# A two-layer graph attention block: product 1 in another order, its hand-overs by halves

### What is the reference?

```python
def gat_layer(x, mask, W, a_src, a_dst, bias, concat):
    xl = (x @ W).reshape(B, N, H, F)                       # layer 1: product 1
    asrc = jnp.einsum('bnhf,hf->bnh', xl, a_src)
    adst = jnp.einsum('bnhf,hf->bnh', xl, a_dst)
    e = jax.nn.leaky_relu(asrc[:, :, None, :] + adst[:, None, :, :], NEG_SLOPE)
    e = jnp.where(mask[..., None], e, NEG_INF)
    attn = jax.nn.softmax(e, axis=1)
    out = jnp.einsum('bsdh,bshf->bdhf', attn, xl)
    ...
    return out + bias
mask = (adj > 0) | jnp.eye(N, dtype=bool)[None]
h = jax.nn.elu(gat_layer(x, mask, W1, att_src1, att_dst1, b1, concat=True))
h = gat_layer(h, mask, W2, att_src2, att_dst2, b2, concat=False)
x = _layernorm(x + h, axis=-1)
```

### What was edited?

The loop over the two banks moves outward: all six matmuls of the first bank, then all six of the second. The mask addition and the drain become two instructions each, one for each bank, and `xl_made`, `masked1_done` and `xl_done` count banks instead of graphs.

```diff
             def leaky1(g):
-                act.wait_ge(xl_done, g + 1)
+                act.wait_ge(xl_done, HG * (g + 1))
...
-            def xl_out(g):
-                nc.vector.tensor_tensor(xl[:, g % LR], ps_xl[:, :, 0:GW], bias1[:], ALU.add).then_inc(xl_done, 1)
+            def xl_out(g, j):
+                nc.vector.tensor_tensor(xl[:, g % LR, j], ps_xl[:, j, 0:GW], bias1[:, j], ALU.add).then_inc(xl_done, 1)
...
-            def mask_scores1(g):
-                source = ps_xl[:, :, HH * F:HH * F + HH].unsqueeze(3).broadcast_to([P, HG, HH, P])
-                every_head = mask[:, g % MR].unsqueeze(1).unsqueeze(1).broadcast_to([P, HG, HH, P])
-                dve.wait_ge(mask_done, g + 1)
-                dve.wait_ge(xl_made, g + 1)
-                nc.vector.tensor_tensor(masked1[:, g % 2].rearrange("p (j h) n -> p j h n", j=HG), source, every_head,
-                                        ALU.add).then_inc(masked1_done, 1)
+            def mask_scores1(g, j):
+                source = ps_xl[:, j, HH * F:HH * F + HH].unsqueeze(2).broadcast_to([P, HH, P])
+                every_head = mask[:, g % MR].unsqueeze(1).broadcast_to([P, HH, P])
+                if j == 0:
+                    dve.wait_ge(mask_done, g + 1)
+                dve.wait_ge(xl_made, HG * g + j + 1)
+                nc.vector.tensor_tensor(masked1[:, g % 2, j * HH:(j + 1) * HH], source, every_head, ALU.add).then_inc(masked1_done, 1)
...
-            def product1(x_part, w_part, first=False, final=False):
-                for j in range(HG):
-                    for c in range(KC):
-                        last = nc.tensor.matmul(ps_xl[:, j, 0:GW], x_part[:, c, :], w_part[:, c, j, :],
-                                                start=(first and c == 0), stop=(final and c == KC - 1))
-                return last
-
-            def product1_first(g):
-                if g == 0:
+            def product1(g, j):
+
+                if g == 0 and j == 0:
                     pe.wait_ge(w1_hi_first_ready, 1)
                     pe.wait_ge(w1_hi_ready, 2)
-                after(pe, xl_done, g)
+                if g > 0:
+                    pe.wait_ge(xl_done, HG * (g - 1) + j + 1)
                 pe.wait_ge(x_hi_done, g + 1)
-                product1(xT_hi[:, g % RING], w1_hi, first=True)
-
-            def product1_rest(g):
-                pe.wait_ge(x_lo_done, g + 1)
-                product1(xT_lo[:, g % RING], w1_hi)
-                if g == 0:
-                    pe.wait_ge(w1_ready, 2)
-                product1(xT_hi[:, g % RING], w1_lo, final=True).then_inc(xl_made, 1)
+                for x_part, w_part in ((xT_hi, w1_hi), (xT_lo, w1_hi), (xT_hi, w1_lo)):
+                    if x_part is xT_lo:
+                        pe.wait_ge(x_lo_done, g + 1)
+                    if w_part is w1_lo and g == 0 and j == 0:
+                        pe.wait_ge(w1_ready, 2)
+                    for c in range(KC):
+                        last = nc.tensor.matmul(ps_xl[:, j, 0:GW], x_part[:, g % RING, c, :], w_part[:, c, j, :],
+                                                start=(x_part is xT_hi and w_part is w1_hi and c == 0), stop=(w_part is w1_lo and c == KC - 1))
+                last.then_inc(xl_made, 1)
...
             def logits1(g):
                 after(pe, lrelu1_done, g)
-                pe.wait_ge(masked1_done, g + 1)
                 for h in range(H):
+                    if h % HH == 0:
+                        pe.wait_ge(masked1_done, HG * g + h // HH + 1)
                     last = nc.tensor.transpose(ps_z1[:, h, :], masked1[:, g % 2, h], ident[:])
                 last.then_inc(z1_made, 1)
```

More of the change, by code:

```diff
@@ L517, in step @@
                 if live(t - 1):
-                    xl_out(t - 1)
+                    for j in range(HG):
+                        xl_out(t - 1, j)
                 if t == 1:
@@ L539, in step @@
                 if live(t):
-                    mask_scores1(t)
+                    for j in range(HG):
+                        mask_scores1(t, j)
                 if (t - 9) % PAIR == PAIR - 1 and live(t - 9):
@@ L662, in step @@
                 if live(t):
-                    product1_first(t)
-                    product1_rest(t)
+                    for j in range(HG):
+                        product1(t, j)
                 if 0 <= t < 4:
```

### What did one profiled run look like?

The page is one execution under the profiler, slowest core; times in us unless marked ns, Lnnn a source line. Parts: engine busy times, 40 slices in busy tenths (PEclk is TensorE's granted clock), DMA queues, the critical chain, the costliest instruction groups (busy, mean ns, idle before and its releaser), DMA issues.

```text
span 369.6 us, 9296 instructions
## 1 busy us (share of the span) xinstructions
PE 357.2 (97%) x2882; PEld 349.8 (95%) x2882; DVE 318.7 (86%) x890; ACT 330.2 (89%) x1221; POOL 306.5 (83%) x623
## 2 busy tenths in 40 slices
PE   8979999999999999999999999999999999999982
PEld 8969999999999999999999999999999999999871
DVE  2986778988898999888999899899998988998885
ACT  2388999999999999999999999999999999999961
POOL 2859889888898899889899988988898888876961
PEclk9999999999999999999999999999999999999997
DMA  7631212233221332322123332312332211111112
GB/s 262 223 114 47 80 49 74 99 102 101 72 62 69 103 101 99 101 90 80 53 83 101 102 99 101 84 61 71 91 99 101 72 59 59 29 59 37 51 59 85
DMA packets 19856, 32.19 MB, mean 87 GB/s; under 512 B 2272, under 2 KB 6880, under 8 KB 19808
## 3 DMA queue, kind: packets, MB, share of 16 engines
q1 hardware_dynamic: 19104, 30.42, 25.7%
q10 hardware_dynamic: 704, 1.18, 0.9%
HBM read 23.20 MB, written 8.39 MB: 85 GB/s over the span
## 4 chain that ended last, share of the span: by engine, by line
PE 92%; DVE 4%; issue 1%; POOL 1%; ACT 1%; POOLq 0%; DVEq 0%
PE ps_xl L611 24%; PE ps_xl L586 24%; PE ps_u L636 15%; PE ps_pT L580 7%; PE ps_l L607 7%; PE ps_z L649 7%; PE ps_l L643 2%; PE ps_z L657 2%; PE ps_z L574 1%; PE ps_l L691 1%; DVE prod L423 1%; DVE masked L466 1%; DVE xl L441 0%; DVE resid L505 0%; POOL attn L263 0%
## 5 line engine op out<-in xcount | busy, mean ns | idle before, releaser
L277 POOL TENSOR_TENSOR hT_lo<-hT,hT_hi 128x256 fp32r<-128x256 f32 x128 | 94.2, 756 | 30.3 <-ACT hT_hi L347 29.8
L342 ACT ACTIVATE prob<-lrelu,negmax 128x128 f32<-128x128 f32 x256 | 103.1, 418 | 0.5 <-DVE negmax L482 0.5
L263 POOL TENSOR_SCALAR attn<-prob,rden 128x128 f32<-128x128 f32 x256 | 90.7, 372 | 6.1 <-DVE rden L498 4.1
L336 ACT ACTIVATE lrelu<-ps_z,xl 128x128 f32<-128x128 f32 x256 | 73.8, 380 | 3.7 <-PE ps_z L649 3.7
L636 PE MATMUL ps_u<-attn1T,xl 128*128 128x128 f32 x512 | 67.8, 275 | 0.1
L636 PEld LDWEIGHTS ps_u<-attn1T,xl 128*128 128x128 f32 x512 | 62.2, 192 | 0.4 <-DVE hT L477 0.4
L505 DVE SCALAR_TENSOR_TENSOR resid<-ps_l,rden,x_sb 128x256 f32<-128x256 f32 x64 | 31.0, 484 | 31.6 <-PE ps_l L607 31.4
L342 ACT ACTIVATION_READ_ACCUMULATOR prob<-lrelu,negmax 128x1 f32 x256 | 54.4, 213 | 0.0
L611 PE MATMUL ps_xl<-w_hi,hT_hi 128*128 128x258 f32 x256 | 53.2, 330 | 0.0
L251 POOL TENSOR_TENSOR xT_lo<-xT_sb,xT_hi 128x256 fp32r<-128x256 f32 x64 | 47.0, 734 | 3.4 <-DVE w_lo L555 3.1
L466 DVE TENSOR_TENSOR masked<-ps_xl,mask 128x512 f32<-128x512 f32 x64 | 42.4, 662 | 4.2 <-PE ps_xl L586 4.0
(11 more groups left out here) (67 smaller groups left out, 833.1 us busy)
## 6 DMA issues: line engine op xcount, KB each, us to landing
xT_sb<-in_xT_dram SPq DMA_DIRECT2D x32, 256.0 KB, 2.8
x_sb<-in_x_dram SPq DMA_DIRECT2D x32, 256.0 KB, 2.8
out_dram<-y_sb SPq DMA_DIRECT2D x32, 256.0 KB, 2.1
adj_sb<-in_adj_dram SPq DMA_DIRECT2D x32, 128.0 KB, 2.1
w1T<-in_W1T_dram SPq DMA_DIRECT2D x1, 512.0 KB, 3.9
w<-in_W_dram ACTq DMA_DIRECT2D x1, 512.0 KB, 5.6
w<-in_W_dram SPq DMA_DIRECT2D x1, 512.0 KB, 7.8
att_all<-in_att_b_dram ACTq DMA_DIRECT2D x1, 384.0 KB, 8.7
```

The costliest lines, as they stand in the source:

```text
L263: last = nc.gpsimd.tensor_scalar(attn1[:, g % 3, h], prob1[:, g % 2, h], rden1[:, g % 3, h:h + 1], 1.0, ALU.mult, ALU.mult)
L277: nc.gpsimd.tensor_tensor(hT_lo[:, g % 2, heads], hT[:, g % 2, heads], hT_hi[:, g % 2, heads].bitcast(F32), ALU.subtract).then_inc(h_lo_do ...
L336: last = nc.scalar.activation(lrelu1[:, g % 3, h], ps_z1[:, h, :], ACT.Prelu, bias=xl[:, g % LR, h // HH, target:target + 1], alpha=NEG_SLOPE)
L342: return nc.scalar.activation(prob1[:, b, h], lrelu1[:, g % 3, h], ACT.Exp, bias=negmax1[:, b, h:h + 1], accum_out=den1[:, b, h:h + 1])
```

### How fast was the old version?

| what | value |
| --- | --- |
| time, median of 3 (lowest to highest) | 371.46 us (370.16 to 371.72) |
| the profiled execution: time, span | 371.37 us, 369.6 us |
| TensorE matmuls busy | 357.2 us, 97% of the span |
| VectorE busy | 318.7 us, 86% |
| ScalarE busy | 330.2 us, 89% |
| GpSimd busy | 306.5 us, 83% |
| chain that ended last | TensorE 92%, VectorE 4% |

### Faster or slower?

New time over old: 1.0035, so close to no change.

The changed kernel takes 372.62 us (median of 10 runs, 371.38 to 373.11); the kernel before, measured beside it, takes 371.58 us (10 runs, 370.12 to 372.69). The ratio is 1.0035 with a 95% interval from 1.0018 to 1.0052: a small loss of 0.35%, clear of the scatter.

What follows compares the result with a forecast made beforehand. TensorE was taken to bound the kernel where the change acts. From 371.5 us, a net 0.7 in the fill (1.2 less 0.5) and 0.3 for TensorE's waits gave about 372.4 us, range 370.4 to 374.6.

Steps and rivals of the forecast that it cites:

- VectorE's second instructions in the fill: In the fill, splitting VectorE's mask addition and drain adds 0.3 us per graph, 1.2 us over four graphs.
- an early start on the first bank: In the fill, starting before the second bank is done gives back about 0.5 us, mainly in the first and fourth graph.
- TensorE's waits: Four more waits per graph for the low part of x cost 0 to 1.3 us over 64 graphs, taken as 0.3.
- TensorE bounds the steady part: Between 200 and 340 us TensorE is busy for all of the 140 us, VectorE for 126.18.
- the order of its matmuls does not change their pace: In product 1 the 12 matmuls and their columns stay, so the change takes nothing from TensorE; already met waits cost little.
- VectorE's added work fits into its idle time: In the steady part, 0.3 us more per graph fits into VectorE's 0.51 us idle before its residual; the step keeps its length.
- The loss was placed in the fill: Between 12 and 24.5 us the chain of waits runs mostly through VectorE; a net loss of 0.7 us was expected there.

### Why was the prediction right, and which of its steps failed?

The forecast of a small loss, 372.4 us, came out (372.62, ratio 1.0035), but for another reason than the one that carried its sum: 1.2 us for VectorE's second instructions in the fill, less 0.5 for an early start on the first bank, plus 0.3 for TensorE's waits. That the sum came out near the measured 1.04 us is luck, as none of the three terms has that size.

What held: TensorE bounds the steady part, the order of its matmuls does not change their pace, and VectorE's added work fits into its idle time. Between an early and a late graph the two kernels' profiled executions moved apart by 0.09 us only. The loss was placed in the fill, and there it is. The term for TensorE's additional waits, taken as 0.3 us, shows as no more than those 0.09 us.

What failed first: the fill's loss was put down to VectorE's second instructions, at 0.3 us per graph. It is not theirs. With the mask addition and the drain put back to whole instructions, in the fill alone or in all graphs, the kernel took 372.76 and 373.16 us, no less than the change; with only these instructions halved and TensorE's order left as it was it took 371.29, ratio 0.9998 to before. The price was too high because it was taken from two separate durations: two halves that follow each other overlap, and the split delays the next instruction by some 0.06 us (0.67 us behind the start of the drain in place of 0.61), 0.12 per graph.

What failed second: starting on the first bank early was to give back 0.5 us, mainly in the first and the fourth graph. In the first graph it did the opposite, and this is the main cause of the loss, 0.85 us. Product 1 of graph 0 needs the low part of the weights, which VectorE is still making. In the order by parts eight of the twelve matmuls can run before it and four follow; by banks four can run, and eight follow. With graph 0 alone put back to the order by parts, and the change kept for the other 63, the kernel took 371.35 us, ratio 0.9999 (0.9980 to 1.0018) to before: no loss that can be measured is left without this one graph. Between two executions that began alike, this kernel's and one of the changed kernel with matmuls put into a later idle time of TensorE, TensorE ended graph 0's product 0.53 us later by banks, VectorE went on 0.53 us later, and 0.85 us were lost when graph 2's maximum was taken (graphs are counted from 0); TensorE, which bounds everything after, was still 0.88 us behind in one of the last graphs. The diff shows it: the wait for the low part stands after four matmuls now. The prediction read how the steady step passes through product 1 and not what graph 0 waits for. In the fourth graph the early start came true and was worth nothing: with graph 0 alone by parts its mask addition began 0.38 us earlier than in the kernel before (21.24 against 21.62, in executions that began alike), and graph 2's maximum, taken behind it, began at 23.86 us against 23.84.

The growth from 0.53 to 0.85 us is argued, not shown by a run of its own: in the later execution one of VectorE's products with the layer 2 weights takes 0.95 us in place of 0.61. In the profile of before these products take 0.42 us where GpSimd stands still (19.66 to 20.4 us) and 0.60 to 0.95 us in most places where it is at work; one that starts just ahead of a GpSimd instruction (13.17 us) takes 0.42 too. The Trainium skill, "SBUF — State Buffer", section "Who interferes with whom", states that a VectorE instruction with two inputs in SBUF contends with a GpSimd instruction that reads SBUF; the trace agrees, with 0.42 against 0.95 us for the same instruction.

What the prediction had not seen at all is the second part of the loss: TensorE's granted clock. In the profiled execution it fell to one half (1.2 GHz) between 28 and 32 us, after an idle time of 1.78 us, and the work there took 4.39 us in place of 2.85, 1.54 us more. In an execution of the kernel before that began like this one it did not fall; the changed kernel was 0.81 us behind it ahead of the fall, and 0.81 and 1.54 make 2.35 of the 2.5 us between the two spans (368.6 and 371.1).

How much of the median this is, is argued and not shown. With six matmuls put into that idle time the kernel took 372.02 us, ratio 1.0017: no execution above 372.44 us, where five of ten of the changed kernel took 372.9 to 373.1. That points to about half of the loss. But the intervals of the two ratios overlap (1.0003 to 1.0031 and 1.0018 to 1.0052), and the one trace with these matmuls, in which the clock stayed at 2.4 GHz, began with slow matmuls; no trace that began so has the fall, filled or not. That the five executions all had the fall is inferred from their mean granted clock of 0.984 to 0.985, which is that of the one with a trace. By this measure the low clock goes with the order of graph 0: the mean is below 0.986 in 18 of 30 executions of the changed kernel and of the two with whole instructions on VectorE, in 10 of 66 of the kernel before, and in none of 23 of the two kernels that have the halves and graph 0 by parts.

Executions of one kernel differ in TensorE's pace from the start: 16 matmuls of two columns took 3.41 us in one execution of the kernel before and 1.93 in another. The Trainium skill, "TensorE: Matmul & The Clock Gate", section "What's actually happening", says that the gate's observation of the engine is free-running and does not reset when a kernel starts. The two executions are compatible with it, and no run here tests it.

What stays open: why the low clock is more frequent with graph 0 by banks. The length of the idle time ahead of the fall doesn't tell: in one execution of the kernel before it was 1.80 us and the clock stayed, and with VectorE's whole instructions in the fill it was 1.59 us and the clock fell. Two of the twelve executions with graph 0 by parts took 373.0 and 373.2 us, at a mean clock of 0.988, and it isn't known why.

### What carries over to other kernels?

When the order of a loop's parts changes, read the first iteration by itself: an operand that is ready long before in every later iteration may still be in the making there, and what stands behind its wait is on the path of the whole fill. Where one engine bounds all that follows, as TensorE did here, a loss of under a microsecond at the start is kept to the end. Price a split instruction by the start of the instruction after it, not by the durations of its halves.

### What did the runs show of the hardware?

- Two halves of a VectorE instruction in a row take 0.72 to 0.76 us where the whole takes 0.66 to 0.69. The next instruction starts 0.64 to 0.67 us after the start of the halves and 0.58 to 0.61 after that of the whole, so single durations of 0.41 us each overstate the pair.
- One kernel's executions fall into groups by TensorE's pace in the first 12 us. In four traces 16 matmuls of two columns take 1.84 to 1.93 us, in the four others 3.41. The first four all show the granted clock at one half from 8 or 9 us on. The four others read 1.00 up to 14 us, though matmuls of 260 columns start every 0.22 us from 10 to 12 us, as those of the first four do at one half, and not every 0.12 as in the steady part: by this the slow start is missing in the profile's clock, and in the mean clock of the execution. A higher mean clock is no sign of a shorter time: in one set of twelve the kernel before took 370.2 to 370.6 us at 0.988 and 0.989, and 371.5 to 372.4 at 0.994.
